# Two-layer adaLN transformer: attention's value steps issued in pairs, with a ring of four probability buffers

### What does this kernel compute?

```python
def _L0_attn_ref(x, w_qkv, w_out):
    qkv = (x @ w_qkv).reshape(b, s, 3, HEADS, HEAD_DIM)
    q, k, v = qkv[:, :, 0], qkv[:, :, 1], qkv[:, :, 2]
    scores = jnp.einsum('bqhd,bkhd->bhqk', q / jnp.sqrt(HEAD_DIM), k)
    scores = jnp.where(causal_mask[None, None], scores, NEG)
    attn = jax.nn.softmax(scores, axis=-1)
    out = jnp.einsum('bhqk,bkhd->bqhd', attn, v).reshape(b, s, HIDDEN)
    return out @ w_out

def _L1_attn_ref(x, q_w, kv_w, c_w):     # rotary positions, 4 key/value heads for 16 query heads, causal
    ...

def _L1_ffn_ref(x, w_gate_up, w_proj):   # ternary weights
    gate, up = jnp.split(jnp.einsum('bsd,hd->bsh', x, ternary_quant(w_gate_up)), 2, axis=-1)
    h = jax.nn.silu(gate) * up
    return jnp.einsum('bsh,dh->bsd', rms_norm(h), ternary_quant(w_proj))

x = x + ga * _L0_attn_ref(layernorm(x) * (1 + ca) + sa, L0_attn_w_qkv, L0_attn_w_out)
x = x + gb * _L0_ffn_ref(layernorm(x) * (1 + cb) + sb, ...)
# and the same again with layer 1
```

### What does the change do?

Value steps are no longer issued one in each step, two steps behind. On every odd step, behind its two pairs of scores, two of them are issued together, those three and two steps back; on even steps there are none. On an odd step all uses of the maxima's banks are issued ahead of the values, one third between the two pairs of scores and two thirds behind the second; on even steps they keep their places. The ring of probabilities has four buffers instead of three and fills all of `shared`, so the widened output weights of layer 1's feed-forward part (`wp1r`), which lay behind the third buffer, move over the projection weights `w0` and `w1`. In the last unit of a layer the four quarters of an output projection lie two ahead of the last two value steps and two behind them.

```diff
 PV_LAG = 2
-RING = 3
-assert NSTEP % RING == 0
+PV_GROUP = 2
+RING = 4
+assert NSTEP % RING == 0 and KT % PV_GROUP == 0 and PV_LAG == PV_GROUP
...
-        w0 = sb("w0", [P, CH, 3 * D])
-        w1 = sb("w1", [P, CH, D + 2 * KV_HEADS * DK])
+        w0_at, w0_a = arena("w0", CH * 3 * D)
+        w1_at, w1_a = arena("w1", CH * (D + 2 * KV_HEADS * DK))
+        w0 = carve(w0_a, 0, [CH, 3 * D], F32)
+        w1 = carve(w1_a, 0, [CH, D + 2 * KV_HEADS * DK], F32)
...
-        wp1r = over("wp1r", shared_at + 24576, [C1, D])
+        wp1r = [over("wp1r0", w0_at, [CH * 3, D]), over("wp1r1", w1_at, [C1 - CH * 3, D])]
...
                     half, j = STEPS[k][:2]
-                    cut = [(len(uses) * i + 1) // 3 for i in range(4)]
+                    odd = k % PV_GROUP == PV_GROUP - 1
+                    cut = [0, len(uses) // 3, len(uses), len(uses)] if odd else [(len(uses) * i + 1) // 3 for i in range(4)]
                     if j == 0:
                         pe.wait_ge(s[f"mr{half}"], PARTS * 16 * (unit + 1))
                     for part in range(3):
                         if part < 2:
                             scores(L, unit, slot, k, part)
-                        elif k >= PV_LAG:
-                            values(L, unit, k - PV_LAG)
-                        elif not first:
-                            values(L, unit - 1, NSTEP + k - PV_LAG)
+                        elif odd:
+                            for before_k in range(k + 1 - PV_GROUP - PV_LAG, k + 1 - PV_LAG):
+                                if before_k >= 0:
+                                    values(L, unit, before_k)
+                                elif not first:
+                                    values(L, unit - 1, NSTEP + before_k)
                         for n, what in uses[cut[part]:cut[part + 1]]:
...
                 if last:
+                    out_project(L, EARLY, (0, 1))
                     for k in range(NSTEP - PV_LAG, NSTEP):
                         values(L, unit, k)
-                        q = 2 * (k - NSTEP + PV_LAG)
-                        out_project(L, EARLY, (q, q + 1))
+                    out_project(L, EARLY, (2, 3))
                     use_bank(L, unit, slot, before, QH, ("out", 1))
```

More of the change, by code:

```diff
@@ L824, in down @@
                                 for part in range(HL):
-                                    mm = pe.matmul(o, gp[n % 2][part][:, c, tok], wp1r[:, c, :],
+                                    mm = pe.matmul(o, gp[n % 2][part][:, c, tok], wp1r[c // (CH * 3)][:, c % (CH * 3), :],
                                                    start=(c == 0 and part == 0),
@@ L1513, in widen @@
                 to = gu1r[i // 4][:, TILE * (i % 4):TILE * (i % 4 + 1)] if i < 8 else \
-                    wp1r[:, 2 * (i - 8):2 * (i - 7), :].rearrange("p c n -> p (c n)")
+                    wp1r[(i - 8) // 3][:, 2 * ((i - 8) % 3):2 * ((i - 8) % 3) + 2, :].rearrange("p c n -> p (c n)")
                 pool.tensor_copy(to, tern_chunk(i)).then_inc(w_wide, 1)
```

### What did one profiled run look like?

One profiled execution on the slowest core, in us unless ns is written; L12 is line 12 of the kernel. 1 busy time (PEld: TensorE's weight loads), 2 busy tenths in 40 slices (PEclk: granted clock), 3 DMA queues, 4 the chain that ended last, 5 costly groups with the idle time before them and its releaser, 6 DMA issues. The chain is left out here.

```text
span 995.1 us, 17810 instructions
## 1 busy us (share of the span) xinstructions
PE 889.6 (89%) x5081; PEld 460.3 (46%) x5086; DVE 737.6 (74%) x1820; ACT 479.3 (48%) x702; POOL 299.3 (30%) x456
## 2 busy tenths in 40 slices
PE   5998999999999987879889659999999999978895
PEld 3662333333445453536446323333343334657775
DVE  6649998898885457562648789989888893586764
ACT  2531666666664633122123413666666666465442
POOL 1330222212122104543715521211222113134355
PEclk9985999999998998999999857999999999999998
DMA  8395554235501141000001532011110000000001
GB/s 301 108 215 85 60 66 57 40 36 64 64 1 34 68 148 43 1 0 1 0 1 41 119 80 41 9 35 42 42 40 19 22 1 2 1 0 1 22 22 43
DMA packets 44663, 49.12 MB, mean 49 GB/s; under 512 B 8240, under 2 KB 38080, under 8 KB 44352
## 3 DMA queue, kind: packets, MB, share of 16 engines
q1 hardware_dynamic: 44608, 48.41, 23.1%
HBM read 35.66 MB, written 12.33 MB: 48 GB/s over the span
## 5 line engine op out<-in xcount | busy, mean ns | idle before, releaser
L992 ACT ACTIVATE shared<-ps 128x1024 f32<-128x1024 f32 (+3 forms) x384 | 297.5, 811 | 178.7 <-PE ps L683 176.5
L667 PE MATMUL ps<-ks_a,qs_a 96*128 96x512 bf16 (+3 forms) x768 | 234.1, 356 | 22.7 <-ACT vall_a L978 9.8
L1208 DVE TENSOR_REDUCE mraw<-ps 128x1 f32<-128x512 f32 (+2 forms) x352 | 227.6, 680 | 14.6 <-PE ps L667 6.4
L1529 POOL TENSOR_SCALAR_AFFINE_SELECT shared<-shared 128x256 f32<-128x256 f32 x256 | 102.7, 408 | 435.9 <-ACT shared L992 432.6
L683 PE MATMUL ps<-qs_a,ks_a 99*128 99x512 bf16 (+3 forms) x768 | 182.0, 331 | 0.8 <-ACT shared L992 0.4
L701 PE MATMUL ps<-shared,vbuf 128*32 128x512 f32 (+3 forms) x1536 | 164.3, 501 | 0.8
L667 PEld LDWEIGHTS ps<-ks_a,qs_a 96*128 96x128 bf16 x768 | 69.3, 100 | 200.6 <-DVE mraw L1208 95.3
L1205 DVE CUSTOM_DVE_ANT_0 ps<-ps,causal 128x384 f32<-128x384 f32 (+1 forms) x256 | 152.4, 651 | 7.3 <-PE ps L667 5.2
L782 PE MATMUL ps<-hT,qs_a 128*128 128x512 f32 x192 | 92.6, 633 | 16.6 <-DVE shared L1395 16.4
L683 PEld LDWEIGHTS ps<-qs_a,ks_a 99*128 99x128 bf16 x768 | 65.6, 99 | 64.9 <-ACT shared L992 36.5
L786 PE MATMUL ps<-hp,gu1r 128*128 128x512 f32 x256 | 64.0, 403 | 12.4 <-DVE qs_a L1449 12.3
(11 more groups left out here) (166 smaller groups left out, 1080.9 us busy)
## 6 DMA issues: line engine op xcount, KB each, us to landing
qs_a<-q_parts SPq DMA_DIRECT2D x96, 128.0 KB, 3.8
ks_a<-k_parts SPq DMA_DIRECT2D x48, 128.0 KB, 5.8
q_parts<-shared SPq DMA_DIRECT2D x16, 192.0 KB, 2.8
q_parts<-attn_a SPq DMA_DIRECT2D x16, 192.0 KB, 2.8
xres<-in_x SPq DMA_DIRECT2D x4, 512.0 KB, 8.5
ks_a<-in_guT SPq DMA_DIRECT2D x1, 2048.0 KB, 7.6
out<-xres SPq DMA_DIRECT2D x4, 512.0 KB, 3.0
k_parts<-shared SPq DMA_DIRECT2D x4, 384.0 KB, 7.0
```

Of the source, the lines that this page charges most:

```text
L667: mm = pe.matmul(ps[:, bank, n * j:n * (j + 1)], qs[0:M_ROW, slot, half, h, P * q:P * (q + 1)], ks[0:M_ROW, slot, 0 if L else h, at:at + n ...
L992: act.activation(prob[:, k % RING, 2 * pair:2 * pair + 2, 0:TILE - off], ps[:, 4 + 2 * pair:6 + 2 * pair, 0:TILE - off], ACT.Exp).then_inc ...
L1208: dve.tensor_reduce(mraw[:, int(kind == "tail"), heads[0]:heads[-1] + 1, half * KT + q], ps[:, bank, 0:m * len(heads)].rearrange("p (h k) ...
L1529: pool.affine_select(out=v, in_=v, compare_op=ALU.is_ge, fill=0.0, base=0, pattern=[[0, 2], [1, P]], channel_multiplier=-1).then_inc(s["dg ...
```

### How fast was the old version?

| | |
|---|---|
| Time, median of 3 runs | 997.92 us (997.05 to 999.11) |
| The profiled execution | 996.87 us, its span 995.1 us |
| Granted TensorE clock, mean | 0.939 |
| TensorE busy (matmul) | 889.6 us, 89% |
| VectorE busy | 737.6 us, 74% |
| ScalarE busy | 479.3 us, 48% |
| GpSimd busy | 299.3 us, 30% |

### What did the forecast say?

VectorE was to set the pace in attention: 27.7 us of work, 2.6 us starved and 0.45 us division waits twice give 31.2 us a unit against 30.55; +0.6 us x 16 = +10 us, so 1007 us, range 984 to 1021.

### Faster or slower?

Slower: a run takes 5.9% more time than it did.

The changed kernel takes 1057.63 us (1054.76 to 1058.90) against 998.34 us for the kernel before: ratio 1.0593, 95% interval 1.0576 to 1.0611. It is 59.3 us slower.

The account below looks back on a forecast made before the run.

Parts of the forecast that it names:

- Both engines nearly full: Attention loop: in a 50 us stretch TensorE is busy 48.65 us and VectorE 45.33 us, nearly full together.
- The saving of 0.25 us a pair: Value steps on TensorE: a pair pays entry and step overhead once, saving 0.25 us six times a unit, 24 us in all.
- VectorE starves behind the long pairs: Attention unit: VectorE idles 0.7 to 1.0 us at long pairs, about 2.6 us a unit, with the unit's end covered.
- row work covers the fourth: Long pair at the unit's end: VectorE's row work covers it, so no starving is counted there.
- The three banks were to cover 2.0 us: Banks of maxima: VectorE lives on three during a pair, at 0.67 us each about 2.0 us of work.
- 2.7 to 3.0 us were to pass without a new bank: Long pair: pair (1.8 to 1.95 us), half of scores (0.42), next maximum (0.22) and its stream and latencies.
- +0.6 us a unit: Attention unit: growth taken from 31.2 us against 30.55 plus some small gaps; times 16 units, +10 us.
- VectorE's work (27.7): VectorE's share of an attention unit: about 0.9 x 30.55 = 27.7 us.
- the waits inside the division (0.9): VectorE in the division of each unit: waits of 0.45 us, twice, added to its work.
- the small gaps that it named: VectorE in a unit: some of the small gaps that exist before the change, put on top of 31.2 us without a size.

### Why was the prediction wrong?

The forecast was 1007 us, slower, in a range of 984 to 1021 us; the kernel takes 1057.6 us against 998.3. The direction and the mechanism of VectorE running dry were right. Its size was taken at about half, and what TensorE itself waits for once a step has no value step was put at nothing.

**The main cause, measured.** Attention runs in 16 units (four heads of one batch element), each of 12 steps of 128 keys; a value step multiplies a step's probabilities with the values, and a use is a matmul for the row maxima into one of three banks that VectorE must have read. Issuing the value steps in pairs, on odd steps only, costs 4.1% by itself: with pairs, and the uses of the maxima's banks in their old order, the kernel took 1039.75 us. The new order of the uses alone, with single value steps, cost 1.2% (1009.07 us). The fourth buffer and the moved weights cost nothing (998.52 us, ratio 1.0009). With one in every step, the value steps, whose inputs were made two steps earlier, filled the time in which VectorE frees a bank and ScalarE finishes its exponentials. In pairs they are missing on even steps, where TensorE waits, and are too long on odd steps, where VectorE waits. In a 50 us stretch TensorE was busy 44.16 us instead of 48.65 and VectorE 40.25 instead of 45.33; a unit took 34.33 us instead of 30.55, and sixteen units make 60.5 us.

The timeline of TensorE gives the balance. For every matmul of a unit the spacing from its start to the next one's is taken, less its streaming (0.22 us for 512 columns); what is left is the entry and exit of a value step (about 0.10 and 0.14 us, or once for a pair) or a wait, put down to what the next instruction needs (a turn is the transpose of the negated maxima). In us a unit, the mean of three to five units of layer 0:

| Kernel | Streaming | Entries and exits of value steps | Waits ahead of scores and values (exponentials) | Waits ahead of uses and turns (banks, negated maxima) | Unit |
|---|---|---|---|---|---|
| before | 25.2 | 2.9 | 0.3 | 2.1 | 30.6 |
| single steps, new order of uses | 25.2 | 2.9 | 0.2 | 3.1 | 31.5 |
| pairs, old order of uses | 25.2 | 1.5 | 1.4 | 5.1 | 33.2 |
| changed | 25.2 | 1.5 | 1.8 | 5.8 | 34.3 |
| before, maxima shortened | 25.2 | 2.9 | 0.2 | 0.1 | 28.5 |
| changed, maxima shortened | 25.2 | 1.5 | 2.2 | 1.6 | 30.5 |
| changed, maxima, exponentials and division shortened | 25.2 | 1.5 | 0.9 | 1.5 | 29.1 |

So the change took 1.4 us a unit off the value steps and added 5.2 us of waits. With pairs and the old order of the uses 3.7 of the 5.1 us at the banks lie on even steps; the new order alone moves its waits to odd steps (2.7 of 3.1 us).

**Both engines nearly full: right.** With the reductions of the maxima shortened to 128 columns, the kernel before fell by 42 us to 954.73 us with TensorE busy 199.99 of 200 us. So VectorE did bound it, and TensorE was close behind.

**The saving of 0.25 us a pair: right.** Two value steps of 512 columns took 1.86 us where one took 1.00, so 0.14 us came from inside the pair, and 0.1 us more is the entry that is paid once. Six of these are the 1.4 us a unit of the balance, in every kernel with pairs; in the time they are covered by the new waits. The Trainium skill, "TensorEngine Tiling (Array Packing)", section "Key Properties", says that a change of tiling mode drains TensorE; the value steps use 128x32 tiles between matmuls of the full array, and these gaps at entry and exit agree with it. The type of the operands alone does not do it: the fp32 transposes of the full array, at 188.40 us in the changed kernel, start 0.22 us after the bf16 matmul of 512 columns before them, and the four of them and the bf16 scores behind them start 0.11 us apart throughout.

**VectorE starves behind the long pairs: right mechanism, mis-sized.** The prediction put 0.7 to 1.0 us at each of three pairs, 2.6 us a unit, and held that row work covers the fourth. The trace of the changed kernel shows 1.35, 1.36, 1.05 and 1.25 us, 5.0 us a unit. Two terms of the estimate were off. The three banks were to cover 2.0 us at 0.67 us each; one alone lasts 0.69 us in its row, but three back to back take 1.87 us, 0.62 each. And 2.7 to 3.0 us were to pass without a new bank; at the first long pair 3.22 us pass: 0.50 from VectorE's start on the three banks to the pair (the last use ahead of it had to wait for its bank), 1.86 for the pair, 0.44 for a half of the scores and 0.42 from the next maximum's matmul to its reduction. At the unit's end the row work is there, but the next use is a masked one with eight matmuls ahead of its reduction, and 1.05 us of idle time stays.

The sum then took the growth as +0.6 us a unit, with 31.2 us from VectorE's work (27.7), the dry stretches (2.6) and the waits inside the division (0.9), and did not add the small gaps that it named. With the measured 5.0 us, and about 0.9 us of small gaps that stay in the changed kernel, the same sum (27.7, 5.0, 0.9 and 0.9) gives 34.5 us, against 34.33 measured.

**The step that was missing: what TensorE waits for on a step without values.** The prediction asked only what the pair takes from VectorE. With the reductions shortened in both kernels VectorE's load is no longer a limit (111 us busy of 200), and the changed kernel was still 28.5 us slower: 983.25 against 954.73 us. There a unit gained 1.4 us at the value steps and lost 2.0 us to waits for exponentials and 1.4 us to waits for banks and turns, of which 0.64 and 0.52 us lie where the next bank is still held by the division. In the kernel before a value step of 0.57 or 1.00 us lay at these places. With exponentials and division shortened as well, the unit fell only from 30.47 to 29.14 us: 0.9 us of waits for exponentials and 1.5 us for banks and turns were left, the largest that of the turned maxima for their negation (0.96 us between starts where about 0.22 would do). So it is no single wait: each short dependence around the score banks and the three banks of maxima shows as soon as the filler is gone. These 28.5 us are not a share of the 59 us: in the changed kernel TensorE's waits and VectorE's dry stretches lengthen the same units, seen from either engine. What stays open is what the pairs would give with every wait removed; no run reached the 27 us a unit to which the balance then adds up.

The Trainium skill, "Perfetto Trace Analysis", section "Matmuls", advises to rotate independent groups through PSUM banks so that their evacuation overlaps the next matmuls. The kernel does so, and the runs here show the other side of it: three banks at 0.62 us a reduction cover 1.87 us, and a stretch of 3.22 us without a new bank outruns them.

### What carries over to other kernels?

Where two engines are both nearly full and are coupled by a few banks, look for the work that waits for neither and see what it covers where it stands; gathering it to save set-up time takes it away from those places. Reckon both sides of a burst: from the first reduction of the banks that are full ahead of it to the first reduction behind it, against what those banks hold; and, for the steps that have lost it, every wait that it used to hide, each against the spacing of the neighbouring starts. Take what a reduction costs from the spacing of starts too, not from the duration in its row. Here 1.4 us a unit saved on TensorE (six pairs at about 0.24 us) was paid for with 5.2 us of new waits, 3.8 us net.

### What did the runs show of the hardware?

The value step's exit costs about 0.14 us beyond its streaming whatever its width: 0.57, 0.78 and 1.00 us between starts at 256, 384 and 512 columns, where four passes at the rate of the full-array matmuls (0.43 us for two of 512 columns) stream in about 0.43, 0.64 and 0.85 us. So a pair saves the same at narrow steps as at wide ones: 0.79 us for widths of 256 and 128, 1.65 us for 512 and 384, 1.86 us for twice 512. The reductions of the maxima turned out to be worth 42 us to the kernel before when only their columns were cut, which is more than pairing could have given even if TensorE alone had set the pace (about 22 us, 16 units of 1.4 us).
